# Gates of a linear-attention layer computed in wide products, loads of x in longer rows, and batch 0 first in the spreading of the running sums

**Profiler page.** One profiled execution on the slowest core, in us unless ns is written; L12 is line 12 of the kernel. 1 busy time (PEld: TensorE's weight loads), 2 busy tenths in 40 slices (PEclk: granted clock), 3 DMA queues, 4 the chain that ended last, 5 costly groups with the idle time before them and its releaser, 6 DMA issues.

```text
span 300.3 us, 6813 instructions
## 1 busy us (share of the span) xinstructions
PE 271.1 (90%) x2491; PEld 179.3 (60%) x2493; DVE 218.7 (73%) x673; ACT 176.3 (59%) x334; POOL 110.8 (37%) x185
## 2 busy tenths in 40 slices
PE   2997999999999999786687999999999999999893
PEld 2895476675766757343243555757576666757672
DVE  5106977365573755656989799999999999857985
ACT  2336644554555545201379987978978787974340
POOL 4000607346172551212112124553545554440543
PEclk9999999999999999999979999999999999999999
DMA  8910000000000000000000000000000000000001
GB/s 208 369 34 2 0 10 11 21 2 17 2 21 17 2 17 3 2 0 0 0 3 0 2 3 0 2 20 1 21 0 20 2 7 15 1 20 1 0 20 35
DMA packets 8416, 6.84 MB, mean 23 GB/s; under 512 B 784, under 2 KB 7696, under 8 KB 8384
## 3 DMA queue, kind: packets, MB, share of 16 engines
q1 hardware_dynamic: 8384, 6.42, 7.0%
HBM read 5.37 MB, written 1.05 MB: 21 GB/s over the span
## 4 chain that ended last, share of the span: by engine, by line
PE 70%; DVE 16%; ACT 5%; issue 4%; POOL 2%; DMA 2%; SPq 0%; POOLq 0%; DVEq 0%; ACTq 0%
PE bank L349 9%; PE bank L506 9%; PE bank L444 8%; PE bank L531 6%; PE pair L382 4%; PE bank L318 3%; PE pair L429 3%; ACT ee L842 2%; PE bank L405 2%; PE bank L336 2%; PE pair L386 2%; PE bank L304 2%; PE bank L267 2%; PE bank L472 2%; DMA gT<-x_dram 2%
## 5 line engine op out<-in xcount | busy, mean ns | idle before, releaser
L842 ACT ACTIVATE ee<-pair 128x1024 f32<-128x1024 f32 x64 | 63.4, 1026 | 2.3 <-PE pair L429 2.2
L349 PE MATMUL bank<-xT,amat 128*128 128x256 f32 x128 | 34.4, 392 | 1.2 <-ACT amat L783 0.8
L444 PE MATMUL bank<-ee,va 128*32 128x256 f32 x512 | 34.8, 390 | 0.0
L506 PE MATMUL bank<-x3T,wup 128*128 128x256 f32 x128 | 34.6, 400 | 0.0
L809 ACT ACTIVATE gT<-bank 128x512 f32<-128x512 f32 x32 | 19.0, 597 | 15.9 <-PE bank L349 15.9
L349 PEld LDWEIGHTS bank<-xT,amat 128*128 128x128 f32 x128 | 22.9, 189 | 7.6 <-issue 3.2
L506 PEld LDWEIGHTS bank<-x3T,wup 128*128 128x128 f32 x128 | 22.2, 189 | 8.7 <-issue 6.7
L1067 POOL TENSOR_TENSOR toT<-lpT,cst 32x1024 bf16<-32x1024 bf16 x14 | 26.7, 1924 | 0.9
L1356 DVE TENSOR_TENSOR pp<-pair,dd 128x512 f32<-128x512 f32 x24 | 16.3, 680 | 13.7 <-issue 11.4
L1056 POOL TENSOR_SCALAR rstd<-mv 128x2 f32<-128x2 f32 x8 | 1.8, 224 | 54.8 <-DVE mv L1339 54.8
L817 ACT ACTIVATE dd<-pair 128x512 f32<-128x512 f32 x24 | 14.3, 594 | 12.3 <-PE pair L370 12.3
(11 more groups left out here) (228 smaller groups left out, 620.2 us busy)
## 6 DMA issues: line engine op xcount, KB each, us to landing
gT<-x_dram SPq DMA_DIRECT2D x2, 512.0 KB, 4.9
xs<-x_dram SPq DMA_DIRECT2D x8, 128.0 KB, 2.1
out_dram<-yo SPq DMA_DIRECT2D x7, 128.0 KB, 1.8
wup<-wup_dram SPq DMA_DIRECT2D x1, 640.0 KB, 6.4
wqT<-wqT_dram SPq DMA_DIRECT2D x1, 512.0 KB, 6.1
wkT<-wkT_dram SPq DMA_DIRECT2D x1, 512.0 KB, 7.1
wdn<-wdn_dram SPq DMA_DIRECT2D x1, 320.0 KB, 6.9
wqkvo<-wqkvo_dram SPq DMA_DIRECT2D x1, 256.0 KB, 5.6
```

The lines of the kernel that those rows point to most:

```text
L349: ins = nc.tensor.matmul(bank[5 - r % 2][:, k * S:(k + 1) * S], amat[:, 2 * r + k, :], xT[:, b % 2, 0:S], start=True, stop=True)
L444: ins = nc.tensor.matmul(bank[4][32 * q:32 * q + 32, (g // 2) * S:(g // 2 + 1) * S], flat[:, first:first + 32], ee[:, g % 2, q, c, :], sta ...
L506: ins = nc.tensor.matmul(bank[bk][:, n * S:(n + 1) * S], wup[:, k, n, :], x3T[:, mm % 2, :], start=True, stop=True)
L842: nc.scalar.activation(ee[:, g % 2, 2 * half_:2 * half_ + 2].rearrange("p q c t -> p (q c t)"), pair[half_][:, :], ACT.Exp, scale=1.0 / (S ...
```

**Starting point.**

- median of 3 runs: 302.42 us (301.75 to 305.25)
- the profiled execution: 302.14 us, its span 300.3 us
- busy share of the span: PE 90%, PE weight loads 60%, DVE 73%, ACT 59%, POOL 37%
- chain that ended last, by engine: PE 70%, DVE 16%, ACT 5%, issue 4%, POOL 2%, DMA 2%
- TensorE busy in 0 to 40 us, of 40: 31.3 us
- TensorE busy in 40 to 120 us, of 80: 80.0 us

**Task.**

```
q, k, v  = x @ Wq, x @ Wk, x @ Wv              # 8 heads
alpha    = sigmoid((x @ Wg + bg) / 16)         # the gates: one number per row and head
state    = alpha * state + k v^T ; out = q . state
y        = (out * sigmoid(x @ Wog)) @ Wo
x        = layernorm(x + y)
...  fp8 linear layer, spiking attention, experts
```

**Patch.** x is loaded in four transfers of two batches, each partition taking four successive rows (2 KB) of x; the constants are loaded in two parts and the identity comes first. ScalarE puts the rows back in order when it copies the turned x. The gates are four products of 512 columns with the gate weights, padded to 32 columns, as the stationary operand, each into 32 partitions of one bank; one ScalarE copy and four TensorE transposes bring them into rows. In the sums, the two chunks of batch 0 are turned, copied and spread ahead of the six chunks of batches 1 to 3 and the eight of batches 4 to 7, and `toT` of batch 0 is written in three parts. In `batch`, the products have a new order: keys 0, values, the inside of the batch before, its state's part, then keys 1 to 3; ScalarE takes all keys ahead of the decays.

```diff
-            return gT[:, 0].rearrange("p h t -> p (h t)")[:, k * B * C * D // 2:(k + 1) * B * C * D // 2].rearrange("p (n d) -> p n d", d=D)
+            return gT[:, 0].rearrange("p h t -> p (h t)")[:, k * 2 * C * D:(k + 1) * 2 * C * D].rearrange("p (n d) -> p n d", d=D)
...
-            sp.dma_start(cst[:], a["cst"]).then_inc(cst_in, 16)
-            for k in range(2):
-                sp.dma_start(xg(k), x_dram[k * B // 2:(k + 1) * B // 2].rearrange("b p c d -> p (b c) d")).then_inc(x0_in[k], 16)
+            sp.dma_start(cst[:, 0:P], a["cst"][:, 0:P]).then_inc(cst_in, 16)
+            for k in range(B // 2):
+                sp.dma_start(xg(k), a["x"][2 * k:2 * k + 2].rearrange("b (p q) d -> (b p) q d", q=2 * C)).then_inc(x0_in[k], 16)
                 if k == 0:
-                    sp.dma_start(wvg[:], a["wvg"]).then_inc(c_in, 16)
+                    sp.dma_start(wvg[:], a["wvg"]).then_inc(wvg_in, 16)
+                elif k == 1:
+                    sp.dma_start(cst[:, P:], a["cst"][:, P:]).then_inc(cst2_in, 16)
...
             def gate_inputs(k):
+                pe.wait_ge(wg_sb, 2)
                 pe.wait_ge(x0T_sb, k + 1)
-                for c in range(2 * C * k, 2 * C * (k + 1)):
-                    ins = nc.tensor.matmul(bank[7][:, c * H:(c + 1) * H], xTa[:, c // C, c % C * P:(c % C + 1) * P],
-                                           wvg[:, H * DV:], start=True, stop=True)
-                if k == B // 2 - 1:
-                    ins.then_inc(z_ps, 1)
+                nc.tensor.matmul(bank[7][32 * k:32 * (k + 1), :], wgp[:], xTa[:, 2 * k:2 * k + 2, :].rearrange("p b t -> p (b t)"),
+                                 start=True, stop=True).then_inc(zc_ps, 1)
+            def turn_gates():
+                pe.wait_ge(zT_sb, 1)
+                for c in range(2 * C):
+                    ins = nc.tensor.transpose(bank[7][:, c * P:(c + 1) * P], zT[:, c * P:(c + 1) * P], ident)
+                ins.then_inc(z_ps, 1)
...
-            def sums_by_row(k, bk):
+            def sums_by_row(k):
+                bk, first, last = ((1, 0, C), (0, C, B), (6, B, 2 * B))[k]
                 pe.wait_ge(ident_sb, 1)
                 pe.wait_ge(lp_sb, 1)
                 bt = bank[bk][:, :].bitcast(BF16)
-                for n in range(B):
-                    ins = nc.tensor.transpose(bt[:, n * P:(n + 1) * P], lp[:, k * B + n, :], identb[:])
+                for n in range(first, last):
...
-                value1(0)
-                pe.wait_ge(c_in, 32)
                 for k in range(B // 2):
                     gate_inputs(k)
+                turn_gates()
+                value1(0)
                 head_products()
                 running_sums()
                 keys(0, 0)
                 keys(0, 1)
-                sums_by_row(0, 0)
-                sums_by_row(1, 6)
+                sums_by_row(0)
+                sums_by_row(1)
                 keys(0, 2)
                 keys(0, 3)
+                decay(0, 0)
+                decay(0, 1)
+                weights(0)
+                sums_by_row(2)
+                pe.wait_ge(lpT_sb, 2)
+                scores(0, 0)
                 pe.wait_ge(g_sb, 4)
                 across_partitions(sw[:, 0:1], 4, wmax, wmax_ps)
-                weights(0)
-                decay(0, 0)
                 pe.wait_ge(lpT_sb, 1)
-                scores(0, 0)
                 scores(0, 1)
-                decay(0, 1)
                 decay(0, 2)
-                state(0)
                 pe.wait_ge(lpT2_sb, 1)
                 pe.wait_ge(w_in, 16 * 3)
                 gate(0)
+                state(0)
                 scores(0, 2)
             def batch(b):
+                keys(b, 0)
                 if b == 1:
                     pe.wait_ge(wmax_all, 1)
                 value1(b)
+                inside(b - 1)
                 across(b - 1)
-                keys(b, 0)
-                inside(b - 1)
+                decay(b, 0)
                 keys(b, 1)
-                decay(b, 0)
                 keys(b, 2)
+                keys(b, 3)
                 decay(b, 1)
-                keys(b, 3)
                 out_proj(b - 1)
...
-                nc.scalar.activation(xTa[:, 2 * k:2 * k + 2, :], bank[k][:, :].rearrange("p (b t) -> p b t", b=2), ACT.Copy)\
+                nc.scalar.activation(xTa[:, 2 * k:2 * k + 2, :].rearrange("p b t -> p (b t)").rearrange("p (n q) -> p q n", q=2 * C),
+                                     bank[k][:, :].rearrange("p (q n) -> p q n", q=2 * C), ACT.Copy)\
                     .then_inc(x0T_sb, 1)
+            def take_gates():
+                act.wait_ge(zc_ps, B // 2)
+                nc.scalar.activation(zT[:], bank[7][:, :], ACT.Copy).then_inc(zT_sb, 1)
...
+            def exp_table():
+                nc.scalar.activation(lz[:, 3, 0, 0:2], half[:], ACT.Exp)
...
-            def take_sums():
-                act.wait_ge(lp_ps, 1)
-                bt = bank[0][:, :].bitcast(BF16).rearrange("p (n t) -> p n t", n=B)
-                nc.scalar.activation(lpT[:, 0:B, :], bt, ACT.Copy).then_inc(lpT_sb, 1)
+            def take_sums(k):
+                bk, first, last = ((1, 0, C), (0, C, B))[k]
+                act.wait_ge(lp_ps, k + 1)
+                bt = bank[bk][:, :].bitcast(BF16)[:, 0:(last - first) * P].rearrange("p (n t) -> p n t", n=last - first)
+                nc.scalar.activation(lpT[:, first:last, :], bt, ACT.Copy).then_inc(lpT_sb, 1)
...
-                take_value1(0)
+                take_gates()
                 log_gates()
                 take_head_products()
+                take_value1(0)
                 take_keys(0, 0)
-                take_sums()
+                take_sums(0)
                 take_keys(0, 1)
+                take_sums(1)
                 take_keys(0, 2)
                 take_keys(0, 3)
+                exp_table()
+                decay(0, 0)
                 take_weights1(0)
-                decay(0, 0)
+                decay(0, 1)
                 take_state(0)
-                decay(0, 1)
                 take_gate(0)
                 decay(0, 2)
...
                 take_value1(b)
                 take_keys(b, 0)
                 take_keys(b, 1)
+                take_keys(b, 2)
+                take_keys(b, 3)
                 decay(b, 0)
-                take_keys(b, 2)
+                take_weights1(b)
                 decay(b, 1)
-                take_keys(b, 3)
                 decay(b, 2)
-                take_weights1(b)
                 take_gate(b)
                 take_state(b)
...
-                    gp.wait_ge(to_sb, 2)
-                    gp.wait_ge(lpT2_sb, 1)
+                    gp.wait_ge(to0_sb, 3)
+                    gp.wait_ge(lpT_sb, 2)
+                    if b >= B // 2:
+                        gp.wait_ge(lpT2_sb, 1)
...
-            def first_sums_to(c):
-                V.tensor_tensor(toT[32:64, c], lpT[32:64, c, :].unsqueeze(1).to_broadcast([32, H, P]),
-                                head_of[32:64].unsqueeze(2).to_broadcast([32, H, P]), ALU.mult).then_inc(to_sb, 1)
+            def first_sums_to(k):
+                dve.wait_ge(lpT_sb, 1)
+                half_ = P // 2
+                for c in ((0,), (1,), (0, 1))[k]:
+                    t = slice(0, half_) if k == 2 else slice(half_, P)
+                    ins = V.tensor_tensor(toT[32:64, c, :, t], lpT[32:64, c, t].unsqueeze(1).to_broadcast([32, H, half_]),
+                                          head_of[32:64].unsqueeze(2).to_broadcast([32, H, half_]), ALU.mult)
+                ins.then_inc(to0_sb, 1)
...
+            def masks_to():
                 for c in range(C):
                     V.tensor_copy(toT[P // 2:P, c].rearrange("p h (u t) -> p (h u) t", u=2),
                                   shut[P // 2:P, P // 2:P].unsqueeze(1).to_broadcast([P // 2, 2 * H, P // 2]))
...
+            def sums_frame():
                 V.memset(two8[:], -FLT_MAX)
+                V.tensor_copy(identb[:], ident).then_inc(ident_sb, 1)
                 V.tensor_copy(fromT[P // 2:P, :, P + P // 2:2 * P], ident[P // 2:P, P // 2:P].unsqueeze(1).to_broadcast([P // 2, B * C, P // 2]))
                 one(V.memset(lp[:, :, 0:P // 2], 0.0))
...
+            def gate_weights():
+                dve.wait_ge(wvg_in, 16)
+                V.memset(wgp[:, H:], 0.0).then_inc(wg_sb, 1)
+                V.tensor_copy(wgp[:, 0:H], wvg[:, H * DV:]).then_inc(wg_sb, 1)
...
-                V.tensor_tensor(lz[:, 0], bank[7][:, 0:B * C * H].rearrange("p (n h) -> p n h", h=H),
-                                bg_r.unsqueeze(1).to_broadcast([P, B * C, H]), ALU.add).then_inc(z_sb, 1)
+                V.tensor_tensor(lz[:, 0].rearrange("p (j q) h -> p j q h", q=2 * C),
+                                bank[7][:, :].rearrange("p (q j r) -> p j q r", q=2 * C, j=B // 2)[:, :, :, 0:H],
+                                bg_r.unsqueeze(1).unsqueeze(1).to_broadcast([P, B // 2, 2 * C, H]), ALU.add).then_inc(z_sb, 1)
...
```

(84 more changed lines are left out.)

**Effect.** Run time went down by 3.0%.

The kernel after took 294.19 us (median of 4 executions, 293.87 to 294.68); the kernel before took 303.3 us in the same comparison (median of 4, 301.75 to 305.25). The ratio is 0.9698, 95% interval 0.9633 to 0.9763: faster by 3%. The profiled execution after took 293.87 us with a span of 292.1 us, against 302.14 and 300.3 us before, so the two traces differ by 8.2 us.

The account below looks back on a forecast made before the run. The prediction took the opening, the first 38 us where TensorE waits for a chain, as the bound; its savings should reach the end. Terms of 1, 3, 1.5 and 0.5 us sum to 6 us: 296.4 us, within 292.5 to 300.5.

Parts of the forecast that it names:

- x comes 1 us sooner: In the opening, longer rows in smaller pieces should bring the last x about 1 us sooner, an estimate.
- The gates save 3 us: In the opening, 6.63 us of tiny gate products become wide ones with copy and transposes, about 3.5 us remaining: 3 us saved.
- Batch 0 ahead of the rest: In the opening's sums, doing batch 0 first saves only 1.5 us, since VectorE's 4.41 us operand work stays.
- The batches save 0.5 us: In the batches, the state's part waits 2.0 us in all for ScalarE; behind the inside products, 0.5 us is saved.
- The way to slower: Three keys on two banks wait for ScalarE in seven batches; values' copy eats the opening's gain: 306 us; slower, chance 0.04.

**Why the time ended where it did, and what the forecast had right.**

The forecast was 296.4 us, 6 us saved; measured were 294.19 us and 8.2 us between the traces. The time lies in the forecast's range, but its sum does not hold term by term: two terms had the right size for a wrong reason, one came to almost nothing, one was four times too small, and the largest cause was not in it. That the total came near is in part luck.

The main cause is TensorE's clock in the opening. Before, all of the opening up to the head products ran at 1.2 GHz: four passes of 256 columns for the values took 1.71 us in the chain of waits and the sixteen passes of the head products 3.63 us. After, the same products fill 2.64 us together, the 2.4 GHz level, and the stretch from the turned x to the end of the head products shrank from 11.96 to 6.31 us: 5.65 of the 8.2 us. That this is the clock, not the number of gate products, is shown by a kernel that kept all small gate products of before and put dense products on constant data ahead of them and between them: its gate passes fell from 0.21 to 0.10 us, the first keys (the products of x and the head products) started at 18.16 instead of 23.38 us, and the first inside product (decayed scores times values, with which the opening ends) at 32.78 instead of 38.01 us; 0.5 us of that is x that landed sooner. The kernel before with the wide gates and the new loads alone had its first inside product at 32.76 us. Dense products ahead of the small ones alone did not hold: there the granted clock fell to 0.50 under the small products, and beside that reading the head products took 3.63 us again.

The Trainium skill, "TensorE: Matmul & The Clock Gate", section "Part 1: The HAM clock gate", says that the engine's default is half rate and that activity releases it. The traces agree: eight turns of x took 1.97 us in the kernel before and 1.09 us behind the dense products.

Point by point:

- **x comes 1 us sooner, by longer rows in smaller pieces.** The size was right between the two traces (1.05 us), the reason wrong. The last part of x landed at about 8.0 us after, at 8.16 before; but only four turns were left behind it, not eight, and eight take 1.97 us. The size is luck as well: in four other traces with the new loads the turns ended 0.4 to 0.75 us sooner than before, and with the old loads x landed anywhere from 7.62 to 8.16 us.
- **The gates save 3 us, since each small product pays for a weight load.** They fell from 6.63 to 3.67 us, 2.96 saved, as forecast. The reading of the row was the step that failed: 0.21 us a pass was a price at the lower clock. At the upper clock the small products take 4 x 0.79 = 3.2 us, less than the wide ones with their copy and turns. And since the clock was not seen, the 2.7 us that the values and the head products gained with it were not in the sum at all.
- **Batch 0 ahead of the rest saves 1.5 us.** This failed. From the first keys to the first inside product it took 14.63 us before, 14.54 after, and 14.89 with the gates and loads changed but the sums as before. The operand for the later batches still stands ahead of the second decayed scores on VectorE.
- **The batches save 0.5 us, from the wait of the state's part for ScalarE.** The direction was right, the size 2.0 us. Putting back the old order in the batches alone brought the distance from the first to the last inside product from 84.48 to 86.87 us. The wait was not what it looked like: the copy that the state's part was said to wait for had ended 0.37 to 0.38 us before, in all six batches, while TensorE was busy with the values. What costs is a change between products with 128 output rows and products with 32: moving one product of 128 rows between two groups with 32 output rows cost 0.32 us in a batch and 2.33 us in all. The old order puts such a group of 32 between the others twice in a batch, the new one once, and its rows show the same prices (0.57 and 1.06 us, against 0.44 and 0.86 without the change). They account for most of the 0.4 us in a batch; for about 0.1 us, two passes of the scores that take 0.98 us before and 0.86 after, the cause stays open.
- **The way to slower, three keys in a row waiting for ScalarE's copies.** It did not happen: three keys in a row, four passes each, take 2.75 us after, 0.92 us a key, where a key took 0.86 or 1.06 us before.

The Trainium skill, "TensorEngine Tiling (Array Packing)", section "Key Properties", says that changing the tiling mode drains TensorE. The run with the moved product agrees, with 0.13 us into the narrow products and 0.19 us out of them; that a drain is what takes this time no trace shows.

What stays open is how much of the gain a luckier execution of the kernel before would show. It ran from 297.67 to 305.13 us beside the experiments, the kernel with the small gates put back fell into two groups (295.72 to 296.5 and 299.4 to 300.93 us), and only longer executions of both were traced. That the shorter ones met the upper clock earlier would fit, but no trace here shows it. The trace after may flatter the change as well: in the three other traces with the wide gates the first keys came at 17.52 to 17.96 us, not at 16.70, since x was turned later and the wide products took 2.85 to 3.17 us instead of 2.33.

**What to carry to other kernels.**

Before pricing a row of TensorE, look for the same shape elsewhere in the trace: 256 columns at 0.43 us a pass in one place and 0.215 in another was a clock level here, and the products behind it paid the same factor of two. A stretch of small products that looks busy can leave the clock low for the large ones that follow; wider products, or filler where nothing else fits, can be worth more than the count of instructions saved. Keep products of one tile shape together: a product of 128 output rows put between two groups of 32 cost 0.3 us here. And trace more than one execution where the times spread: the kernel before spread over 7.5 us, nearly as much as the change gained.

**What the runs showed of the hardware.**

- The granted clock read 1.00 in the first 22 us of the kernel before, although its values and head products there took twice what they took after. It read 0.50 only where the clock had been up and fell again, as in the kernel with dense products ahead of the gates. The duration of a known product is the safer witness.
- The clock fell after a short wait too: with the old batch order behind the new opening TensorE did 0.57 us of work from 28 to 31 us, the granted clock read 0.50 from 33 us, and four passes of the keys took 2.01 us, where they took 1.06 at the same place of the next batch.
- ScalarE's copy of 128 x 512 numbers took 0.60 us in its plain form before and 1.02 to 1.09 us in the form that puts the rows of x back in order (the last two 2.04 us together). That is a price of the longer rows of the loads.
